# A two-layer graph network on one core: the self product of layer 1 made beside the gathers, and a new last stage

### Which function is being tuned?

```python
edge_index = jnp.stack([src, dst])

# layer 0
x_l = x @ W_l.T + b_l
agg = segment_sum(x_l[src], dst, 6250)
deg = segment_sum(ones, dst, 6250)
out = agg / maximum(deg, 1)[:, None] + x @ W_r.T
h = layernorm(x + out)

# layer 1
msg = h[dst] @ W_neigh.T + b_neigh
neigh = segment_sum(msg, src, 6250) / maximum(deg_of_src, 1)[:, None]
out = relu(h @ W_self.T + b_self + neigh)
z = layernorm(h + out) * ln_gamma + ln_beta
result = layernorm(h + z)
```

### What does the change do?

While layer 1 gathers, the first 49 rounds of sixteen chunks also handle one tile of h each. SyncE loads it from DRAM, TensorE transposes it after chunk 1 and multiplies it by W_self in four parts after chunks 8, 10, 12 and 14, ScalarE copies the transpose out of PSUM, VectorE adds `b_self` one round later, and SyncE stores the result in `u_scratch` in DRAM. The last stage of layer 1 is written anew. TensorE transposes `acc` directly, without the mean being made first, and has only the product by W_neigh left; the division by the degree is part of VectorE's first operation. GpSimd adds `has * b_neigh` to the loaded u, and `beta` to h. VectorE's passes are fused to four `scalar_tensor_tensor` and two `bn_stats` per tile, each normalization has its own small tiles, and the last scaling is an activation on ScalarE, a tile later. TensorE has four banks for the products instead of two. Layer 0 does what it did. In the diff the new semaphores and the code of layer 0 that is only written in another way are left out.

```diff
--- before.py
+++ after.py
@@ -143,6 +143,20 @@
         t_nb = flat[:, 2 * D:4 * D].rearrange("p (b d) -> p b d", b=2)
         t_own = flat[:, 4 * D:6 * D].rearrange("p (b d) -> p b d", b=2)
         r, y = flat[:, 6 * D:7 * D], flat[:, 7 * D:8 * D]
+        hin, uout, h_t = (flat[:, k * D:(k + 1) * D] for k in (8, 7, 0))
+        part_t = flat[:, 0:2 * D].rearrange("p (b d) -> p b d", b=2)
+        rr = flat[:, 2 * D:3 * D]
+        yy = flat[:, 3 * D:5 * D].rearrange("p (b d) -> p b d", b=2)
+        hb = flat[:, 5 * D:7 * D].rearrange("p (b d) -> p b d", b=2)
+        assert 9 * D <= 6 * EC
+        u_in = [a[:, 0:D] if a.dtype == f32 else a[:, 0:D].bitcast(f32) for a in (g_loc[0], g_idx[0], g_loc[1], g_idx[1])]
+        mv_a = sb("mv_a", [P, 2], f32)
+        mv_b = sb("mv_b", [P, 2], f32)
+        sd_a = sb("sd_a", [P, 1], f32)
+        sd_b = sb("sd_b", [P, 1], f32)
+        rs_a = sb("rs_a", [P, 1], f32)
+        rs_b = sb("rs_b", [P, 2], f32)
+        nb_b = sb("nb_b", [P, 2], f32)
         st = sb("st", [P, 6], f32)
         mv = sb("mv", [P, 2], f32)
         sd = sb("sd", [P, 1], f32)
@@ -151,6 +165,7 @@
 
         tables = [nc.dram_tensor(f"table{l}", [T * P, TW], f16, kind="Internal").ap() for l in range(2)]
         h_dram = nc.dram_tensor("h_scratch", [T * P, D], f32, kind="Internal").ap()
+        u_dram = nc.dram_tensor("u_scratch", [T * P, D], f32, kind="Internal").ap()
 
         s_pad = sem("s_pad")
         s_edges = sem("s_edges")
@@ -196,6 +211,27 @@
         s_tails = sem("s_tails")
         s_res = sem("s_res")
         s_st = [sem(f"s_st{k}") for k in range(2)]
...
         block = ctx.enter_context(nc.Block())
         XG = 12
@@ -278,18 +314,48 @@
                 def load(t, k, n=P):
                     sp.dma_start(own[0:n, k, :], source[ds(t * P, n), :] if not isinstance(t, int)
                                  else source[t * P:t * P + n, :]).then_inc(s_own[k], 16)
-
-                def tile(t, k, load_next=True):
-                    n = LAST if layer == 1 and isinstance(t, int) and t == T - 1 else P
-                    sp.wait_ge(s_res, layer * T + t + 1)
+                    if layer == 1:
+                        sp.dma_start(u_in[k], u_dram[ds(t * P, P), :] if not isinstance(t, int)
+                                     else u_dram[t * P:t * P + P, :]).then_inc(s_uin[k], 16)
+
+                def tile(t, k):
                     rows_of = (lambda a: a[t * P:t * P + n, :]) if isinstance(t, int) else (lambda a: a[ds(t * P, n), :])
-                    sp.dma_start(rows_of(target), res[0:n, k % 2, :]).then_inc(s_st[k % 2], 16)
                     if layer == 0:
-                        sp.dma_start(rows_of(tables[1]), res_tab[0:n, k % 2, :]).then_inc(s_st[k % 2], 16)
+                        n = P
+                        sp.wait_ge(s_res, t + 1)
+                        sp.dma_start(rows_of(target), res[:, k % 2, :]).then_inc(s_st[k % 2], 16)
+                        sp.dma_start(rows_of(tables[1]), res_tab[:, k % 2, :]).then_inc(s_st[k % 2], 16)
+                    else:
+                        n = LAST if isinstance(t, int) and t == T - 1 else P
+                        if not isinstance(t, int) or t + OB < T:
+                            sp.wait_ge(s_y, t + 1)
+                            load(t + OB, k)
+                        sp.wait_ge(s_out, t + 1)
+                        sp.dma_start(rows_of(target), res[0:n, k % 2, :]).then_inc(s_st[k % 2], 16)
+                        return
                     if not isinstance(t, int) or t + OB < T:
                         last = isinstance(t, int) and t + OB == T - 1
-                        load(t + OB, k, LAST if last and layer == 0 else P)
-
+                        load(t + OB, k, LAST if last else P)
+
+                if layer == 1:
+                    for k in range(2):
+                        sp.wait_ge(s_st[k], stored(0, T - 1 - (T - 1 - k) % 2, k))
+
+                    def side(t):
+                        sp.dma_start(hin, h_dram[t * P:t * P + P, :] if isinstance(t, int)
+                                     else h_dram[ds(t * P, P), :]).then_inc(s_lin, 16)
+
+                    def side_store(t):
+                        sp.wait_ge(s_lev, t + 1)
+                        sp.dma_start(u_dram[t * P:t * P + P, :] if isinstance(t, int)
+                                     else u_dram[ds(t * P, P), :], uout).then_inc(s_lst, 16)
+                    side(0)
+                    with sp.Fori(1, T) as t:
+                        sp.wait_ge(s_ltr, t)
+                        side(t)
+                        side_store(t - 1)
+                    side_store(T - 1)
+                    sp.wait_ge(s_lst, 16 * T)
                 sp.wait_ge(s_mm, chunk0(layer) + CHUNKS[layer])
                 for t in range(OB):
                     load(t, t)
@@ -364,6 +430,22 @@
                 gathers(0, first=(layer == 0))
                 with pool.Fori(1, CHUNKS[layer] // U) as i:
                     gathers(i)
+
+            pool.wait_ge(s_deg, 2)
+
+            def biases(t, k):
+                if not (isinstance(t, int) and t == 0):
+                    pool.wait_ge(s_ub, t)
+                nc.gpsimd.tensor_scalar(hin, vec[2], has[:, ds(t, 1)], None, ALU.mult).then_inc(s_bb, 1)
+                pool.wait_ge(s_bb, t + 1)
+                pool.wait_ge(s_uin[k], 16 * ((t - k) // OB + 1))
+                nc.gpsimd.tensor_tensor(u_in[k], u_in[k], hin, ALU.add).then_inc(s_ub, 1)
+                pool.wait_ge(s_own[k], loaded(1, t, k))
+                if not (isinstance(t, int) and t < 2):
+                    pool.wait_ge(s_y, t - 1)
+                nc.gpsimd.tensor_tensor(hb[:, k % 2, :], own[:, k, :], vec[4], ALU.add).then_inc(s_hb, 1)
+            for t in range(T):
+                biases(t, t % OB)
 
         @block.vector
         def _(dve):
@@ -592,9 +674,17 @@
                 V.tensor_scalar(where[:, k % PB, 0:CHUNKS[1]], iota_chunk[:, 0:CHUNKS[1]], hi_ring[:, k:k + 1], None,
                                 ALU.is_equal).then_inc(s["where"], 1)
 
-            def chunks(layer, i, first=False, last=False, place=False):
+            def evict(t):
+                dve.wait_ge(s_lproj, t + 1)
+                if not isinstance(t, int):
+                    dve.wait_ge(s_lst, 16 * t)
+                V.tensor_tensor(uout, ps[:, 1, :], vec[1], ALU.add).then_inc(s_lev, 1)
+
+            def chunks(layer, i, first=False, last=False, place=False, side=None):
                 g = GROUP[layer]
                 for k in range(U):
+                    if side is not None and k == U // 2 - 2:
+                        evict(side)
                     if k % H == 0 and not (first and layer == 0 and k == 0):
                         dve.wait_ge(s_hot, chunk0(layer) + U * i + k)
                     if k == 0:
@@ -631,7 +721,10 @@
                     hand_over(1, 0, 0)
                     dve.wait_ge(s_zero, 7 + T)
                     chunks(1, 0, first=True)
-                    with dve.Fori(1, iters - 1) as i:
+                    chunks(1, 1, side=0)
+                    with dve.Fori(2, T + 1) as i:
+                        chunks(1, i, side=i - 1)
+                    with dve.Fori(T + 1, iters - 1) as i:
                         chunks(1, i)
                     chunks(1, iters - 1, last=True)
                 dve.wait_ge(s_acc, group0(layer) + GROUPS[layer])
...
+                if layer == 1:
+                    break
+                begun, per = steps[0], 6
+
...
-                    else:
-                        link(V.scalar_tensor_tensor(r, vec[2], has[:, ds(t, 1)], part, ALU.mult, ALU.add))
-                        link(V.tensor_tensor(r, r, vec[1], ALU.add))
-                        link(V.scalar_tensor_tensor(r, r, 0.0, own[:, k, :], ALU.max, ALU.add))
-                        norm_stats(r, T + 2 * t)
-                        link(V.tensor_scalar(y, r, mv[:, 0:1], rs[:, 0:1], ALU.subtract, ALU.mult))
-                        link(V.tensor_tensor(y, y, vec[3], ALU.mult))
-                        link(V.tensor_tensor(y, y, vec[4], ALU.add))
-                        link(V.tensor_tensor(y, y, own[:, k, :], ALU.add))
-                        norm_stats(y, T + 2 * t + 1)
-                        if free is not None:
-                            dve.wait_ge(s_st[slot], free)
-                        V.tensor_scalar(res[:, slot, :], y, mv[:, 0:1], rs[:, 0:1], ALU.subtract,
-                                        ALU.mult).then_inc(s_res, 1)
...
+
+            def shift(t, slot):
+
+                dve.wait_ge(s_db, t + 1)
+                if not (isinstance(t, int) and t < 2):
+                    dve.wait_ge(s_out, t - 1)
+                link(V.reciprocal(rs_b[:, slot:slot + 1], sd_b[:]))
+                V.scalar_tensor_tensor(nb_b[:, slot:slot + 1], mv_b[:, 0:1], -1.0, rs_b[:, slot:slot + 1], ALU.mult,
+                                       ALU.mult).then_inc(s_nb, 1)
+
+            begun, per = steps[0], 6
+
```

(220 more changed lines are left out.)

27 lines of the change are left out of this document (7 added, 20 removed).

### What did one profiled run look like?

One profiled execution on the slowest core, in us unless ns is written; L12 is line 12 of the kernel. 1 busy time (PEld: TensorE's weight loads), 2 busy tenths in 40 slices (PEclk: granted clock), 3 DMA queues, 4 the chain that ended last, 5 costly groups with the idle time before them and its releaser, 6 DMA issues.

```text
span 4265.6 us, 57125 instructions
## 1 busy us (share of the span) xinstructions
PE 2781.9 (65%) x11308; PEld 1195.8 (28%) x11308; DVE 2610.8 (61%) x6523; ACT 815.1 (19%) x2156; POOL 1897.4 (44%) x2073
## 2 busy tenths in 40 slices
PE   1000188888888888866999655555555555568887
PEld 0000033333333333322455211112111111124443
DVE  3878877777777777754555444444444444448887
ACT  0300044444444444410222000000000000002222
POOL 0600166666666666664000366666666666630000
PEclk9555599999999999977999765665566665669999
DMA  3300066656656666664333566666666666671111
GB/s 140 121 0 0 25 166 166 167 162 165 166 164 164 166 167 166 165 203 136 98 103 103 156 175 178 173 175 173 175 176 176 175 174 170 168 115 59 59 59 49
DMA packets 201222, 586.38 MB, mean 137 GB/s; under 512 B 34672, under 2 KB 35502, under 8 KB 201196
## 3 DMA queue, kind: packets, MB, share of 16 engines
q0 software_dynamic: 148480, 488.56, 42.3%
q1 hardware_dynamic: 52716, 97.53, 7.3%
HBM read 534.51 MB, written 51.44 MB: 137 GB/s over the span
## 4 chain that ended last, share of the span: by engine, by line
PE 39%; DVE 19%; issue 16%; DMA 10%; DVEq 6%; another core or an unknown queue 4%; ACT 2%; SPq 2%; POOL 2%; POOLq 0%; ACTq 0%
PE ps L703 37%; DMA rows<-table,idx_ring 8%; DVE acc L577 4%; DVEq L571 3%; DVE flat L496 2%; DVE onehot L564 2%; POOL rows L359 2%; DVE flat L497 1%; DVE flat L498 1%; DVE where L592 1%; PE ps L805 1%; DVE st L651 1%; PE ps L808 1%; DVE spot L590 1%
## 5 line engine op out<-in xcount | busy, mean ns | idle before, releaser
L359 POOL DMA_INDIRECT rows<-table,idx_ring x1856 | 1794.6, 967 | 1438.0 <-issue 453.5
L703 PE MATMUL ps<-rows,onehot 128*128 128x512 f16 (+1 forms) x5568 | 1378.6, 384 | 782.5 <-DVE acc L577 614.7
L577 DVE TENSOR_TENSOR acc<-acc,ps 128x513 f32 x928 | 638.7, 688 | 850.8 <-remote 328.4
L703 PE MATMUL ps<-where,put 128*128 128x464 f16 x3328 | 801.1, 363 | 380.3 <-ACT put L852 297.8
L703 PEld LDWEIGHTS ps<-rows,onehot 128*128 128x128 bf16 x5568 | 537.3, 113 | 1645.9 <-DVE acc L577 749.2
L564 DVE TENSOR_SCALAR onehot<-iota_node,loc_ring,rows 128x128 bf16<-128x128 f16 x1856 | 583.4, 322 | 281.2 <-DMA rows<-table,idx_ring 250.1
L851 ACT ACTIVATE put<-spot,flat 128x128 f16<-128x128 f16 x832 | 334.1, 402 | 1099.4 <-DVE spot L590 754.3
L703 PEld LDWEIGHTS ps<-where,put 128*128 128x128 f16 x3328 | 267.4, 97 | 696.5 <-issue 371.3
L592 DVE TENSOR_SCALAR where<-iota_chunk,hi_ring 128x928 f16<-128x928 f16 x832 | 380.4, 457 | 0.0
L865 ACT ACTIVATE flat<-acc,rdeg 128x512 f32 (+1 forms) x98 | 69.4, 710 | 1577.5 <-DVE rdeg L640 1574.0
L703 PE MATMUL ps<-w_a,flat 128*128 128x512 f32 x784 | 355.1, 596 | 0.1
(11 more groups left out here) (131 smaller groups left out, 1368.0 us busy)
## 6 DMA issues: line engine op xcount, KB each, us to landing
rows<-table,idx_ring POOLq DMA_INDIRECT x1856
table<-rows SPq DMA_DIRECT2D x98, 257.0 KB, 3.7
h_scratch<-rows SPq DMA_DIRECT2D x49, 256.0 KB, 2.0
rows<-h_scratch SPq DMA_DIRECT2D x49, 256.0 KB, 2.7
acc<-in_x SPq DMA_DIRECT2D x4, 3072.0 KB, 23.5
rows<-in_x SPq DMA_DIRECT2D x48, 256.0 KB, 3.3
out<-rows SPq DMA_DIRECT2D x48, 256.0 KB, 2.0
w_a<-in_w_l_t SPq DMA_DIRECT2D x1, 1024.0 KB
```

Of the source, the lines that this page charges most:

```text
L359: nc.gpsimd.indirect_dma_start(out=rows[:, k % GB, :], out_offset=None, in_=tables[layer][:, :], in_offset=bass.IndirectOffsetOnAxis(ap=id ...
L577: V.tensor_tensor(tile_acc, tile_acc, part, ALU.add).then_inc(s_acc, 1)
L703: return nc.tensor.matmul(*args, skip_group_check=True, **kw)
```

### What were the times without the change?

| | us |
|---|---|
| median of 3 runs | 3786.76 (3784.0 to 3786.78) |
| span of the profiled execution | 4265.6 |
| TensorE busy in it | 2781.9 |
| VectorE busy | 2610.8 |
| GpSimd busy | 1897.4 |
| ScalarE busy | 815.1 |

### What was predicted before the run?

The prediction took layer 1's gathers (GpSimd's issue) and last stage (TensorE and VectorE, then VectorE) to set the time: 3787 - 165 for the last stage + 25 for side work, about 3645 us, range 3585 to 3710.

### Faster or slower?

New time over old: 0.9671, so faster.

The changed kernel takes 3662.72 us (median of 4 runs, 3661.7 to 3663.74) against 3786.77 us: a ratio of 0.9671 with a 95% interval of 0.9658 to 0.9685, 124 us less. Its profiled execution has a span of 3662.0 us, as long as the timed ones. The profiled execution of before was 479 us longer than its timed ones, so its gather stages are not to be set beside those of after; the first experiment supplies a trace that is.

What follows compares the result with a forecast made beforehand.

Steps and rivals of the forecast that it cites:

- The extra time of the first profile lies in the gathers, whose real pace is 1.25 us: Gather stages: the profile's extra 479 us over 1856 gathers is 0.26 us each, so 1.25 us instead of 1.50.
- VectorE will set a tile, at 5.7 us for 9.1, which is 165 us less: Layer 1's last stage: VectorE's six passes, five small operations and gaps set each of 49 tiles, saving about 165 us.
- That both engines had to be relieved: Layer 1's last stage: TensorE falls to 3.5 us of products plus about 0.6 of transposes, VectorE from nine passes to six.
- The side work costs about 25 us, since TensorE's clock rises with its work: Layer 1's gathers: 22 us of TensorE work per 20 us round at half clock; higher clock fits most, about 25 us over 49 rounds.
- GpSimd's three passes will take at least 2.1 and perhaps 4 us a tile: Layer 1's last stage: GpSimd gets three passes a tile, priced from a 0.70 us copy at 2.1 to perhaps 4 us.

Runs made afterwards that it cites:

- the first experiment: The kernel before, run again with no edit to get a trace not 479 us longer than the timed runs; 3792.68 us in one run.

### Why was the prediction right?

The kernel became 124 us faster (3786.8 to 3662.7 us, ratio 0.967), and the prediction (faster, 3645 us, 3585 to 3710) holds. The main cause: the last stage of layer 1 went from 459.5 to 314.6 us, because a tile takes 6.11 us where it took 8.91. TensorE is busy for 4.5 us of a tile where it was for 7.8, and VectorE for 5.2 where it was for 7.3. The gather stage gave 20 us of the gain back. 145 - 20 is 125 us. These stretches are from traces of both kernels with spans of 3791 and 3662 us; the other 4 us between these spans lie ahead of both stages, where the kernels do the same.

**The extra time of the first profile lies in the gathers, whose real pace is 1.25 us.** Right. With the kernel before run again, 320 gathers passed in 400 us, and the last stage was as long as in the first trace, 459.5 against 459 us. Without this step the page of before would have led astray, since by it the gather stage of layer 1 looks some 220 us longer than it is.

**VectorE will set a tile, at 5.7 us for 9.1, which is 165 us less.** Right in the mechanism, and in the size too good by 20 us. Of the 145 us, 48 x (8.91 - 6.11) = 134 are the tiles; 8 more come from the start, where the first tile now reaches VectorE 7.2 us after the last sum and not 15.5, and 2 from the end. The term that was mis-sized is the tile. Before it took 8.91 us and not 9.1, and the first profile has the same 8.91 (48 tiles from 3821.7 to 4249.6 us); 9.1 comes out of it if the 444 us from the first of these starts to the end of the kernel are divided by 49. VectorE's passes of the kernel before were also miscounted, as nine for a tile where the trace has ten, but the sum did not use that. After it took 6.11 and not 5.7: VectorE's six long passes measured 0.70 to 0.77 us, 4.37 in sum where 4.1 was reckoned, the small ones 0.90 where 0.8 was, and the gaps 0.84 where 0.7 was (the sum had 0.1 us to spare). The gaps hold what a loop costs VectorE: in unrolled tiles near the end the starts lie 5.96 us apart, in the loop of four tiles 24.45 us for four, with 0.3 to 0.73 us of nothing ahead of each tile. The chain of waits of the stage after, in its middle (start, us, what), is VectorE from end to end:

```profile
3501.21 0.19 DVE mv_b L813
3501.55 0.27 issue
3501.82 0.06 DVEq L263
3502.06 0.06 issue
3502.12 0.76 DVE flat L786
3502.91 0.11 DVEq L788
3503.07 0.70 DVE flat L789
3503.80 0.71 DVE st L790
```

Before, the same view of the stage is TensorE, with ScalarE's copies of the two transposes in series behind its products:

```profile
3499.95 6.88 PE ps L703 x16
3506.83 0.01 issue
3506.84 0.58 ACT flat L873
3507.42 0.49 ACT flat L874
3507.91 0.14 issue
3508.05 0.63 PE ps L805 x4
3508.68 0.44 PE ps L808 x4
```

TensorE, busy for 73% of the time instead of 88%, does lose clock for it (0.95 where it was 1.00), and some products of a tile take 5.4 us instead of 3.6. The timeline of after has one that starts at 3502.53 and lasts 5.40 us, and VectorE's next tile begins at 3508.20, with the same 0.30 us of gap that other tiles show behind products at full clock. In two other tiles that gap was 0.46 us, and the very last tile began some 0.4 us late. So the slower clock costs about 1 us in the whole stage.

**That both engines had to be relieved** was implied by the sum. With TensorE's transposes and products of the last stage done twice, which is its old amount of work, a tile took 7.73 us with TensorE busy for 300 of 300 us, and the kernel 3750.9 us: 88 of the 124 us are gone. The last stage was still 63 us shorter than before. Most of that is a gap that is closed: before, TensorE stood idle for 50.5 us of the stage, 1.03 us a tile, for the most part until ScalarE had copied the transposes out. This kernel also pays for the side work among the gathers (20 us), which a kernel that relieves VectorE alone would not have, so that such a kernel could gain some 60 us (an estimate: the 63 us of the last stage without the 20).

With three more passes on VectorE a tile took 9.11 us and the kernel 3810.6 us, more than before the change: the 145 us that the last stage had gained were all gone. That shows that VectorE sets the tile, but not what relieving TensorE alone would bring, as VectorE had more to do there (8.1 us a tile) than before the change (7.3 us). With 7.3 us and the gaps of 0.84 us a tile would take some 8.1 us (an estimate from these rows), 40 us less than before in the stage, of which the side work takes 20; no run tried it. Each half alone brings a part, and the 145 us of the last stage need both. That three passes cost 148 us and not 107 has its own cause: in 47 of 49 tiles one of the three ran into GpSimd's addition and took about 1.6 us instead of 0.70.

**The side work costs about 25 us, since TensorE's clock rises with its work.** Right in the mechanism: the granted clock rose. The size came near (20 us), but no sum led to the 25: by half clock throughout the working had 22 us of work for 20 us of gathers, and 25 us was put for what the clock would leave of that. That it was so close is in part luck. Without the side work (and so without the product by W_self in the result) the kernel took 3644.3 us, and the stretch with the gathers 1588.4 us in place of 1608.9. In 700 us of gathers TensorE was busy for 486 us without and 514 us with the side work, at a granted clock of about 0.61 and 0.82: 28 us more for work that is worth 140 us at full clock. GpSimd issues a gather every 1.25 us without the side work and every 1.28 us with it (559 and 547 in 700 us). So a product that needs 3.6 us a tile in the last stage costs 0.4 us a tile among the gathers.

What it does cost is due to the product. With one of its four parts left, and all loads, stores, transposes and evictions kept, the stretch took 1591.9 us, so 17 of the 20 us are gone. In the full kernel a few waits of GpSimd for a row buffer grow from 0.3 us to as much as 3.1 us, 98.8 us in sum where it is 80.2 us without the side work and 78.0 us with a quarter of the product. They come where TensorE has fallen behind, with product parts of 1.10 us at full clock, 2.06 us at half clock, between its sums. The wait for W_self ahead of the first sum added nothing that could be told from scatter (3644.3 and 3646.1 us with and without it). TensorE is idle for 16.5 to 16.9 us there with or without that wait, since GpSimd's first gather waits 28 us for the table.

**GpSimd's three passes will take at least 2.1 and perhaps 4 us a tile.** 4.2 us (1.58 + 1.3 + 1.27), which stays below VectorE's 6.11.

The error in the total is thus one of size: 20 us too much for the last stage, 5 us too much for the side work, which made up for part of it.

### What carries over to other kernels?

- Where two engines are both near the length of a stage (here 8.9 us a tile, TensorE busy for 88% and VectorE for 82%), one has to be relieved with the other: of 145 us in this stage 63 were left when TensorE kept its old load. Price the new stage by the busiest engine that is left, with its small operations and gaps, and with what the loop itself costs.
- Work of TensorE that depends on nothing late is cheap in a stage in which TensorE runs at half clock with gaps: look for a stage whose granted clock is low and whose pace is another engine's. Spread it in pieces, since a ring of buffers forgives only so much delay at once.
- When the profiled execution is much longer than the timed ones, find out which stage holds the difference before its waits are believed; a count of the instructions that set the pace does it.

### What did the runs show of the hardware?

- VectorE and GpSimd hold each other up on some pairs of operations. A VectorE addition of two f32 tiles in SBUF that took 0.70 us alone took 1.65 us when it began while GpSimd added two tiles in SBUF, and ended 0.56 us behind it. The timeline of after has two such cases at the start of the stage, the pass `rr = max(rr, 0) + own` (L789, 0.69 us as a rule) and one pass of L803 (0.75 us as a rule):

```profile
3360.64 1.26 POOL L446 TENSOR_TENSOR flat<-rows,edges 128x512 f32<-128x512 f32 x1
3360.83 1.62 DVE L789 SCALAR_TENSOR_TENSOR flat<-flat,rows 128x512 f32<-128x512 f32 x1
...
3363.96 1.68 POOL L442 TENSOR_TENSOR g_idx<-g_idx,flat 128x512 f32<-128x512 f32 x1
...
3364.75 1.44 DVE L803 SCALAR_TENSOR_TENSOR flat<-flat,rs_a 128x512 f32<-128x512 f32 x1
```

  Both end 0.55 us after GpSimd's addition. With TensorE's work of the last stage done twice, the pass of L789 met GpSimd's addition to u in most tiles and took 0.69 to 1.75 us. In five of the six tiles from 3434 to 3476 us of that trace it began 0.27 to 0.80 us into the addition, took 1.02 to 1.54 us, and ended 0.54 to 0.55 us behind it each time. The other way round, GpSimd's addition took 1.78 us instead of 1.27 when VectorE's pass had begun 0.04 us earlier, and that pass kept its 0.69 us. Later in the stage of after GpSimd's additions of beta begin beside VectorE's statistics, which read one tile and keep their 0.69 us. The Trainium skill (SBUF — State Buffer, Who interferes with whom, and its summary of rules for kernel authors) says that a VectorE instruction with two SBUF inputs contends with a GpSimd instruction that reads SBUF, and that the second one to issue blocks until the first finishes. The traces agree on who is held up; the held instruction is done about 0.15 us sooner than its own 0.69 us after the other's end. No run moved GpSimd's operation away, so this rests on the timelines and not on an experiment made for it.
- On GpSimd a multiplication of 128x512 f32 by one number per partition took 1.58 us, longer than an addition of two tiles, 1.27 us, and more than twice a copy, 0.70 us.
- The granted clock gave back most of the time that the side work needed: it went from 0.61 to 0.82 in the gathers. It fell from 1.00 to 0.95 where work was taken away, in the last stage.
- A loop over four tiles costs VectorE about 0.6 us a round more than the same tiles unrolled (24.45 us against 4 x 5.96).
